# Causal attention layer: preparing the next sequence sooner, and taking the maxima from products over all 512 keys

**Profile.** The page is one execution under the profiler, slowest core; times in us unless marked ns, Lnnn a source line. Parts: engine busy times, 40 slices in busy tenths (PEclk is TensorE's granted clock), DMA queues, the critical chain, the costliest instruction groups (busy, mean ns, idle before and its releaser), DMA issues. The chain is left out here.

```text
span 2813.4 us, 60471 instructions
## 1 busy us (share of the span) xinstructions
PE 2047.8 (73%) x15467; PEld 897.6 (32%) x15467; DVE 1814.8 (65%) x6236; ACT 1537.5 (55%) x2969; POOL 1231.5 (44%) x2050
## 2 busy tenths in 40 slices
PE   3888888888888888888878788888871111499960
PEld 1233222223323333322222222232221111488850
DVE  3787778787778787666667666666633333466656
ACT  1687777777777776755556555555551111244423
POOL 1354445454445444433334333333323555355556
PEclk9999999999999999977789778888875555699985
DMA  4344434443344444332233322333205000332224
GB/s 115 96 104 106 110 105 126 102 108 105 104 105 104 105 121 98 79 80 62 65 71 90 79 62 65 70 88 76 63 17 173 31 31 29 95 113 94 72 71 143
DMA packets 246413, 248.53 MB, mean 88 GB/s; under 512 B 21750, under 2 KB 216136, under 8 KB 245896
## 3 DMA queue, kind: packets, MB, share of 16 engines
q1 hardware_dynamic: 236968, 225.80, 31.9%
q0 software_dynamic: 9088, 18.89, 2.0%
HBM read 130.95 MB, written 115.20 MB: 87 GB/s over the span
## 5 line engine op out<-in xcount | busy, mean ns | idle before, releaser
L615 ACT ACTIVATE probs<-score_b 128x640 f32<-128x640 f32 (+4 forms) x2048 | 1113.2, 568 | 663.6 <-PE score_b L470 380.2
L742 DVE CUSTOM_DVE_ANT_0 junk<-score_a,decay 128x512 bf16<-128x512 f32 x1024 | 683.5, 686 | 235.2 <-PE score_a L447 217.9
L447 PE MATMUL score_a<-near 48*128 48x512 bf16 (+3 forms) x1552 | 569.1, 379 | 234.9 <-DVE maxima L742 162.7
L488 PE MATMUL heads_sum<-probs,values 128*9 128x256 f32 (+3 forms) x6144 | 567.3, 475 | 0.1
L447 PEld LDWEIGHTS score_a<-near 48*128 48x128 bf16 x1552 | 146.2, 95 | 801.8 <-DVE maxima L742 563.6
L742 DVE CUSTOM_DVE_ANT_0 junk<-score_a,causal 128x128 bf16<-128x128 f32 (+3 forms) x528 | 252.5, 488 | 211.0 <-PE score_a L447 187.0
L470 PE MATMUL score_b<-near 51*128 51x512 bf16 (+3 forms) x1024 | 315.3, 351 | 83.1 <-ACT probs L615 79.8
L868 POOL TENSOR_SCALAR_AFFINE_SELECT probs<-probs 128x512 f32<-128x512 f32 x256 | 163.2, 637 | 444.5 <-ACT probs L615 444.3
L861 POOL TENSOR_SCALAR_AFFINE_SELECT probs<-probs 128x512 f32<-128x512 f32 x256 | 175.6, 686 | 375.1 <-ACT probs L615 375.0
L464 PE MATMUL score_b<-near 51*128 51x128 bf16 (+3 forms) x1024 | 307.5, 309 | 2.9 <-ACT probs L615 1.4
L466 PE MATMUL score_b<-far 51*128 51x512 bf16 (+3 forms) x1024 | 296.3, 304 | 0.0
(11 more groups left out here) (200 smaller groups left out, 3154.3 us busy)
## 6 DMA issues: line engine op xcount, KB each, us to landing
near<-split_terms SPq DMA_DIRECT2D x128, 384.0 KB, 8.1
split_terms<-parts SPq DMA_DIRECT2D x96, 384.0 KB, 3.1
split_terms<-parts SPq DMA_DIRECT2D x96, 256.0 KB, 3.1
far<-split_terms SPq DMA_DIRECT2D x256, 96.0 KB, 2.5
split_terms<-parts SPq DMA_DIRECT2D x96, 128.0 KB, 3.4
rows<-gathered_rows SPq DMA_DIRECT2D x39, 264.0 KB, 2.7
x_in<-in_x SPq DMA_DIRECT2D x32, 256.0 KB, 3.3
rows<-returned_rows SPq DMA_DIRECT2D x32, 256.0 KB, 3.4
```

Source lines behind the costliest of these rows:

```text
L447: nc.tensor.matmul(ps[:, 0:keys], head_rows(par, Q_UP, h, TERM_ROWS)[:, P * qt:P * (qt + 1)], head_rows(par, K_DOWN, h, TERM_ROWS)[:, 0:ke ...
L488: last = nc.tensor.matmul(heads_sum[32 * j:32 * j + HD + 1, first:end], values[par][:, kt, HEADS_PER_GROUP * g + j, :], probs[:, slot, at: ...
L615: nc.scalar.activation(probs[:, u, 0:wide], score_b[u % 2][:, first:first + wide], ACT.Exp).then_inc(b_exped, 1)
L742: nc.vector.tensor_tensor_reduce(out=junk[:, u % 4, 0:keys], in0=ps[:, 0:keys], in1=table, scale=1.0, scalar=NEG, op0=op, op1=ALU.max, acc ...
```

**Starting point.**

| What | Value |
| --- | --- |
| median of three runs | 2810.21 us (2809.81 to 2816.58) |
| profiled execution's own time, and its span | 2815.17 us, 2813.4 us |
| busy share of the span: TensorE, VectorE, ScalarE, GpSimd | 73%, 65%, 55%, 44% |
| granted TensorE clock, 400 to 1000 us (first layer) | 0.97 to 0.98 |
| granted TensorE clock, 1260 to 1980 us in stretches of 60 us (causal layer) | 0.77 to 0.87 |
| matmuls of line 447, 512 and 128 columns into `score_a`, whole span | 401 ns and 239 ns |

**Reference program.**

```python
h = x + _attention(_rmsnorm(x, g1), wq, wk, wv, wo)      # x is layer-normalised first
# _attention, 16 heads of 8 features:
q = (x @ wq).reshape(B, S, HEADS, HEAD_DIM).transpose(0, 2, 1, 3)
k = (x @ wk).reshape(B, S, HEADS, HEAD_DIM).transpose(0, 2, 1, 3)
q = q * cos + _rotate_half(q) * sin
k = k * cos + _rotate_half(k) * sin
scores = jnp.einsum('bhqd,bhkd->bhqk', q, k) * scale
scores = jnp.where(causal, -jnp.inf, scores)
attn = jax.nn.softmax(scores, axis=-1)
out = jnp.einsum('bhqk,bhkd->bhqd', attn, v)
```

**Patch.** In the causal layer, the transpose of the normalised input moves from (1, 1) to (0, 13), the query product from (1, 4) to (0, 15), the rotated query product from (1, 8) to (1, 1), the key product from (1, 14) to (1, 4), the rotated key product from (2, 2) to (1, 8), and the two splits from (1, 12) and (2, 7) to (1, 6) and (1, 12). VectorE's and GpSimd's steps move with them. Both stores of parts are now issued ahead of the load of the third group's row of maxima. Apart from that, the products for the maxima of the causal layer have 512 columns in every step, where they had 128, 256, 384 or 512; VectorE reads as many of them as before.

```diff
-SPLIT_AT = {DECAYED: [(1, 6), (1, 9), (2, 2), (2, 6)], CAUSAL: [(1, 12), (2, 7)]}
+SPLIT_AT = {DECAYED: [(1, 6), (1, 9), (2, 2), (2, 6)], CAUSAL: [(1, 6), (1, 12)]}
-TURN_AT = {DECAYED: (0, 15), CAUSAL: (1, 1)}
-QUERIES_AT = {DECAYED: (1, 3), CAUSAL: (1, 4)}
+TURN_AT = {DECAYED: (0, 15), CAUSAL: (0, 13)}
+QUERIES_AT = {DECAYED: (1, 3), CAUSAL: (0, 15)}
+KEYS_AT = {DECAYED: (1, 14), CAUSAL: (1, 4)}
...
-                for i in range(n // 2):
+                for i in range(n if kn == CAUSAL else n // 2):
                     store_parts(p, kn, 1 - par, i)
                 if ka:
                     load_max_rows(scored(b, 2, par, ka, kp))
-                for i in range(n // 2, n):
+                for i in range(n if kn == CAUSAL else n // 2, n):
                     store_parts(p, kn, 1 - par, i)
...
-                keys = SEQ if kind == DECAYED else P * (qt + 1)
+                keys = SEQ
...
-                        if (g, u) == (1, 8) and kn == CAUSAL:
+                        if (g, u) == (1, 1) and kn == CAUSAL:
                             take_bank(qrot_taken, p - decayed + 1)
...
-                        if (g, u) == (1, 14) and kn:
+                        if (g, u) == KEYS_AT.get(kn):
                             take_bank(k_taken, p + 1)
...
-                        if (g, u) == (2, 2) and kn == CAUSAL:
+                        if (g, u) == (1, 8) and kn == CAUSAL:
                             take_bank(krot_taken, p - decayed + 1)
...
-                        if (g, u) == (1, 9) and kn == CAUSAL:
+                        if (g, u) == (1, 2) and kn == CAUSAL:
                             dve.wait_ge(qrot_made, p - decayed + 1)
...
-                        if (g, u) == (1, 14) and kn == CAUSAL:
+                        if (g, u) == (1, 4) and kn == CAUSAL:
                             dve.wait_ge(k_made, p + 1)
...
-                        if (g, u) == (2, 2) and kn == CAUSAL:
+                        if (g, u) == (1, 8) and kn == CAUSAL:
                             dve.wait_ge(krot_made, p - decayed + 1)
...
-                        if (g, u) == (1, 9) and kn == CAUSAL:
+                        if (g, u) == (1, 3) and kn == CAUSAL:
                             wait_apart(pool, pool_passed, qrot_taken, p - decayed + 1)
...
-                        if (g, u) == (2, 3) and kn == CAUSAL:
+                        if (g, u) == (1, 9) and kn == CAUSAL:
                             wait_apart(pool, pool_passed, krot_taken, p - decayed + 1)
```

**Predicted.** It took TensorE to set the pace in the causal stage. Gains of 45 + 65 + 32 = 142 us, less 50 us for columns, gave about 92 us off 2810: 2718 us, range 2655 to 2805.

**Outcome.** Run time went up by 2.0%.

| Kernel | Median, us | Range, us | Ratio to the kernel before, 95% interval |
| --- | --- | --- | --- |
| before | 2810.05 | 2809.81 to 2816.58 | 1 |
| after | 2863.64 | 2859.39 to 2869.76 | 1.0198 (1.0154 to 1.0242) |

The change made the kernel slower, by 53.6 us. The difference lies in the causal layer, about slices 17 to 30 of the line PEclk, which is the granted clock in tenths in 40 equal slices of the span. Before the change the two lines were

The account below looks back on a forecast made before the run.

Parts of the forecast that it names:

- The wait for the loaded parts goes, 45 us: At causal sequence starts: the last split 11 steps sooner removes TensorE's wait on all 16 sequences, 2.8 us each, 45 us.
- Half-clock stretches go with the wait, 65 and 32 us: In causal sequences: of 72 us behind starts nearly all is regained, 65; of 64 us in mid-sequence about half, 32.
- The columns cost 50 us: Wider causal products for the maxima: 82 us over 64 groups, part falling into TensorE's idle moments, so 50 us charged.
- The arithmetic of 1.28 us a group: Widening a causal group's 16 products to 512 columns at full clock: 4 x (0.16 + 0.11 + 0.05) = 1.28 us added.
- The strongest way to the other side, 2860 us: Clock still falls at the earlier preparation; 45 us back against 82 us of columns, about 2860 us; slower had chance 0.17.
- this second stretch: Half-clock time in the middle of some causal sequences: 6 us in two of three, 64 us, about half expected back.

**Why the prediction was wrong.**

The main cause of the slowdown is the move of the preparation, which is now earlier and denser, not the wider products. With the preparation moved and the products left narrow the kernel took 2935.37 us, 1.050 of the time before; with the products widened and the preparation left in place it took 2788.37 us, 0.994. What the move does is to lengthen the time that TensorE spends at half clock, its 1.2 GHz level: in the mean of 14 sequences of the causal layer it was 22.3 us a sequence before and 40.0 us with the move alone. A sequence grew by 7.7 us; 17.7 us more at half pace, an estimate from these rows, cost at most half of that, 8.9 us. TensorE's idle time was 10.4 us a sequence in both, so it isn't idle time that was added. The wider products then brought the half-clock time down to 24.5 us and the kernel to 2863.64 us. How much of the move's harm is its density, and how much the places that it leaves with less work, is open: no run began the preparation early and spread it out.

- *The wait for the loaded parts goes, 45 us.* Right. It was 28.2 us in ten sequences before, 2.8 each, and no such row was left after; the last of a sequence's four groups of 16 steps, which ends with it, became 2.27 us shorter per sequence.
- *No charge for new waits.* This was missing from the sum. The preparation hands one PSUM bank from TensorE to VectorE or ScalarE and back at each step. Packed into fewer steps, TensorE's waits in front of that bank grew from 18.2 to 49.6 us in 600 us of the causal layer, by more than the 28.2 us saved there, while other idle time of TensorE shrank: all of it together was 10.4 us a sequence before and 9.8 after. So the saving was eaten up, but these waits don't make the slowdown by themselves. Moving the packed preparation four steps later removed the 1.4 us wait for the rows that are transposed and still took 2855.66 us, with other waits for that bank: it isn't the place of the transpose.
- *Half-clock stretches go with the wait, 65 and 32 us.* This is the step that failed. The idle time at a sequence start was taken for what drops the clock, for nearly all of the stretch behind it and for half of a second one. Per sequence TensorE was at half clock for 22.3 us before and 24.5 us after, so nothing came back. The clearest new fall is in the third group, which kept full clock before: 0.9 us at half clock there became 7.7, because two float32 products had left the seam of the second and third group. Two products that nobody reads, put at that seam, brought it to 0.0 and the kernel from 2863.64 to 2842.55 us. Another part lies at the loop turn, every second sequence start, where ScalarE stood still for 2.0 us or more: the sequences behind it took 66.6 us in the mean and the others 58.7. The turn isn't new, but before the change the two were 60.4 and 57.2 us. With the loop written out over four sequences the time was 2835.58 us. With both edits it was 2812.69 us, level with the kernel before (ratio 1.0028, 0.9997 to 1.0059), although the waits for the bank were all still there (53.3 us in 600). Neither edit was tried on the kernel before, so what they would gain there is open.
- *The columns cost 50 us.* Wrong in sign. The arithmetic of 1.28 us a group took every added column for a loss. At full clock the fourth group took 12.07 us with wide products and 11.85 us with narrow ones, 0.22 us; TensorE waits for ScalarE there, 0.18 to 0.52 us at a time with the narrow ones. And with the columns there is less time at half clock: with the moved preparation they cut it from 40.0 to 24.5 us a sequence, with the old one from 22.3 to 16.4.
- *The strongest way to the other side, 2860 us.* It came within 4 us of the measured time, and by luck. It had the wait saved and the clock still falling in every sequence, which happened, but it put the fall at the crowded preparation. Of the four groups only the third, behind the preparation, had more time at half clock than before; the first went from 11.2 to 10.4 us and the second from 9.0 to 5.9. And it charged the columns in full, where they gave time back.

The rows of before held a warning: in nine of the 14 sequences the second group, which begins some 13 to 16 us behind the wait for the load, was at half clock for 13.7 us or more of its 19, so idle waiting at the start couldn't be the only cause. The forecast saw this second stretch and still let half of it go with the wait. The Trainium skill, page "TensorE: Matmul & The Clock Gate", section "A second HAM failure mode: psum-queue depth-cycling", describes a kernel whose TensorE pauses briefly but often between groups of products and falls back and forth between the two levels; the traces here agree in part: in the third group of one sequence the clock fell at 1556 us with no wait above 0.91 us in the ten microseconds before it, but with the two unused products the same group kept full clock although the waits of the preparation stayed. On the loop turn, the page "Runtime: NRT & Kernel Launch" of the Trainium skill, section "Instruction fetch mechanics", says that a taken branch to code that isn't at hand makes an engine wait for its instructions. ScalarE's 2.0 us with no releaser, once per turn, would fit; that it was fetching was not measured.

**What to carry to other kernels.**

Where TensorE's granted clock moves between its levels in the stage to be changed, work on TensorE has no fixed price: more of it can be free or better, and taking it out of a place can cost more than it weighs, as the two products did at the seam of two groups. Before moving a chain of small steps, list the waits between its steps and ask whether a tighter packing turns one wait at the end into many in the middle. When two edits come together, run each alone: here the one that looked like a cost was the gain, and the one that looked like the gain was the cost.

**What the runs showed of the hardware.**

- Added TensorE work made a kernel faster in three comparisons: wider products 16 us on the kernel before (2804.16 to 2788.37, measured side by side), 72 us on the moved preparation (2935.37 to 2863.64, measured apart), and two unused products per sequence 21 us (2863.64 to 2842.55, measured apart).
- TensorE can stay at half clock while it has no gap: from 1586 to 1594 us of the changed kernel it was busy 8.00 us of 8 and its clock was 0.50 throughout. Short waits followed, and it was still at 0.60 on average from 1601 to 1622 us. Why it took so long is open.
- At a loop turn an engine can stand still with no releaser shown: in the changed kernel ScalarE for 2.0 to 2.2 us at each turn of the loop over two sequences that the causal stage shows, with the loop over four TensorE for 2.9 and 3.4 us and GpSimd for 2.3 and 2.5 us; before the change VectorE for 4.1 us at one turn and ScalarE for 1.7 and 2.3 us at two others.
